# Softmax sums of the first attention taken by ACT, scores in two row tiles, and identity products in PE's waits

**Trace summary.** How to read it: one execution, slowest core, us unless ns; L and a number is a source line. 1 busy time by engine, 2 the same in 40 slices (tenths; PEclk the granted TensorE clock), 3 DMA queues, 4 the chain that set the end, 5 groups by cost and what they waited for, 6 DMA issues and landing times.

```text
span 159.3 us, 3900 instructions; the slowest of 8 cores (153.3 to 159.3 us)
## 1 busy us (share of the span) xinstructions
PE 127.9 (80%) x1575; PEld 93.8 (59%) x1575; DVE 84.2 (53%) x237; ACT 68.8 (43%) x226; POOL 63.7 (40%) x57
## 2 busy tenths in 40 slices
PE   6799956886899665266358939999999898999991
PEld 2476434463748444155357838877677676778650
DVE  1618998794693585222698893010002949491012
ACT  3036975932654221360000353948381827265410
POOL 6711902936919599169999960000000000000000
PEclk9999999999999999555558996999999999999999
DMA  5999999999999999999980064799999998000001
GB/s 120 253 274 277 325 202 339 352 327 354 333 348 356 335 343 352 337 337 354 331 302 12 4 228 107 274 274 300 327 325 343 335 331 329 16 0 4 0 0 66
DMA packets 6657, 39.14 MB, mean 246 GB/s; under 512 B 928, under 2 KB 1584, under 8 KB 2160
## 3 DMA queue, kind: packets, MB, share of 16 engines
q1 hardware_dynamic: 6640, 38.91, 74.9%
HBM read 38.64 MB, written 0.26 MB: 244 GB/s over the span
## 4 chain that ended last, share of the span: by engine, by line
PE 54%; DVE 20%; POOL 11%; issue 5%; ACT 4%; DMA 3%; DVEq 0%; SPq 0%; POOLq 0%
PE ps L1098 18%; PE ps L1082 15%; POOL ring L676 6%; DMA ring<-attn_w 3%; PE ps L447 3%; DVE region L919 2%; PE ps L1108 2%; PE ps L712 2%; PE ps L1010 2%; DVE m L918 2%; DVE xs L654 2%; PE ps L705 2%; PE ps L1058 2%; ACT ring L588 2%; POOL ring L386 2%
## 5 line engine op out<-in xcount | busy, mean ns | idle before, releaser
L676 POOL TENSOR_TENSOR ring<-ring 128x1024 bf16<-128x1024 f32 x20 | 37.1, 1893 | 3.3 <-DVE region L657 3.3
L1203 ACT ACTIVATE region<-ps,small 128x64 f32<-128x64 f32 x128 | 27.5, 343 | 7.2 <-PE ps L1082 7.1
L1098 PE MATMUL ps<-ring,region 128*64 128x256 f32 x256 | 29.2, 382 | 0.0
L1082 PE MATMUL ps<-region,ring 128*128 128x64 bf16 x768 | 25.6, 195 | 3.7 <-DVE region L956 2.5
L1082 PEld LDWEIGHTS ps<-region,ring 128*128 128x128 bf16 x768 | 24.2, 100 | 6.9 <-issue 4.1
L1098 PEld LDWEIGHTS ps<-ring,region 128*64 128x64 f32 x256 | 17.8, 137 | 9.6 <-issue 1.1
L1171 DVE SCALAR_TENSOR_TENSOR region<-ps,gsl,region 128x256 bf16<-128x256 f32 x8 | 3.9, 484 | 35.5 <-ACT region L1211 27.0
L676 DVE TENSOR_TENSOR ring<-ring 128x1024 bf16<-128x1024 f32 x12 | 15.4, 1370 | 0.0
L1194 ACT ACTIVATE region<-ps 128x512 bf16<-128x512 f32 x4 | 2.4, 610 | 23.1 <-PE ps L1058 23.1
L1211 ACT ACTIVATE region<-ps,gsl 128x256 bf16<-128x256 f32 x8 | 3.8, 473 | 17.8 <-PE ps L1098 17.8
L588 ACT ACTIVATE ring<-ring,nmax 128x120 f32<-128x120 f32 x32 | 10.0, 388 | 3.1 <-DVE nmax L506 3.1
(11 more groups left out here) (203 smaller groups left out, 216.6 us busy)
## 6 DMA issues: line engine op xcount, KB each, us to landing
ring<-experts SPq DMA_DIRECT2D x32, 1024.0 KB, 25.3
ring<-ffn_w SPq DMA_DIRECT2D x2, 1024.0 KB, 10.7
region<-attn_w SPq DMA_DIRECT2D x1, 1024.0 KB, 14.2
ring<-attn_w SPq DMA_DIRECT2D x2, 376.0 KB, 6.0
ring<-lora_b SPq DMA_DIRECT2D x4, 80.0 KB, 9.2
xs<-x SPq DMA_DIRECT2D x1, 256.0 KB, 3.0
ring<-attn_w SPq DMA_DIRECT2D x1, 256.0 KB, 5.5
out<-xs SPq DMA_DIRECT2D x2, 128.0 KB, 1.8
```

Of the source, the lines that this page charges most:

```text
L676: eng.tensor_tensor(w1b[s][:, k, :, 0], w1[s][:, k, :], w1b[s][:, k, :, 1], ALU.subtract).then_inc(done, 1)
L1082: last = pe.matmul(bank(e % 4)[:, j * CAP:j * CAP + CAP], w1b[s][:, k, j * P:j * P + P, t], xg[:, k, i, e, :], start=(k == 0 and (t, i) == ...
L1098: last = pe.matmul(bank(4 + r % 2)[CAP * i:CAP * i + CAP, 0:D], h[:, e % 4, j, :], w2[e % SLOTS][:, j, :], start=(j == 0), stop=(j == EF - 1),
L1203: last = act.activation(h[:, e % 4, j, :], bank(e % 4)[:, j * CAP:j * CAP + CAP], ACT.Gelu_apprx_tanh, bias=b1T[:, e, j:j + 1])
```

**Starting point.**

| what | before |
|---|---|
| median of 3 runs | 163.08 us |
| the profiled execution | 161.06 us, span of its slowest core 159.3 us |
| busy, share of the span | PE 80%, DVE 53%, ACT 43%, POOL 40% |
| end of the first attention (second half of x, L575) | 35.3 us |
| end of the FFN (second half of x, L665) | 53.1 us |
| maximum of the logits (L891) | 61.98 to 62.17 us |
| Sinkhorn rounds (L1010, L1018) | 67.7 to 76.1 us |
| DVE reciprocals of the sums (L522) | 1.75, 0.96 and 0.95 us |
| granted clock of PE | 1.00 up to 55 us, 0.97 in 55 to 65, 0.50 in 65 to 82, 0.85 in 82 to 92, 0.79 in 92 to 100, 1.00 after |

**Computes.**

```python
x = x + tanh(g_xattn[0]) * attention0(layernorm(x), ctx, mask)      # 16 heads of 16, softmax over 120 keys, Wout
x = x + tanh(g_ffn[0])   * ffn0(layernorm(x))                       # weights quantised to 8 bits, + LoRA, exact gelu
x = x + tanh(g_xattn[1]) * attention1(layernorm(x), ctx)            # one head of 256
x = x + tanh(g_ffn[1])   * moe(layernorm(x))                        # 16 experts, 256 -> 1024 -> 256
# quantised: scale = max|w| / 127;  clip(round(w / scale), -128, 127) * scale
# moe: logits = (x @ gate_query.T) / exp(log_temp); six Sinkhorn rounds; each expert takes its 32 best tokens,
#      y = gelu(x_e @ w1 + b1) @ w2 + b2;  out[token] += gate * y
```

**Change tried.**

- The exponentials give the softmax sums as they go (`accum_out` on ACT). DVE inverts the small table of sums, ACT widens the reciprocals to 16 columns a head, PE turns them by a product with the identity, ACT copies them to SBUF, and DVE multiplies. The half-ones products go, and the weighted values are taken in single chunks.
- A chunk's scores are two products of 64 rows into two PSUM banks instead of one of 128 rows.
- `keep_busy` issues identity products in PE's waits: in the attention, between the layers, and in each Sinkhorn round.
- Quantising clips no more: two passes on POOL instead of three. One of DVE's searches for the greatest weight and the scale of the second matrix move past the attention. The FFN's bias is added before the second quantising, and its input is split per k.
- The root's epsilon is added by POOL; the gate of the second attention is put on V by ACT, not on the reciprocals by DVE.
- POOL splits 3 halves instead of 5 before the fourth layer norm, and 15 after it.
- The second expert's products no longer wait for the gates' sums and the scaled b2; the third's and fourth's do, and the second expert's gelu.

```diff
@@ PE, first attention
-                pe.matmul(bank(SB[c % 3], 4 * C), qT[:, g // 2, n * P:n * P + P], kbd[:, g // 2, g % 2::2, :],
-                                  start=True, stop=True).then_inc(s_mm, 1)
+                for i in range(2):
+                    rows = slice(64 * i, 64 * i + 64)
+                    at = g % 2 + 4 * i
+                    last = pe.matmul(bank(SB[n][i], 2 * C), qT[rows, g // 2, n * P:n * P + P], kbd[rows, g // 2, at:at + 3:2, :],
+                                     start=True, stop=True, tile_position=(64 * i, 0))
+                last.then_inc(s_mm, 1)
...
             def transposed(c):
-                pe.wait_ge(s_exp, 4 * (c + 1))
                 if c >= 2:
                     probs_copied(pe, c - 2)
+                if 2 <= c <= 6:
+                    keep_busy(pe, 2, 2 + c % 2, 2)
+                pe.wait_ge(s_exp, 4 * (c + 1))
...
+            def reciprocals_spread(m, n):
+
+                pe.wait_ge(rinv_ready, 4 * m + 3 + n)
+                pe.matmul(bank(RB[m][n])[:, D + n * P:D + n * P + P],
+                          rinv_rows[:, n, m * HM:m * HM + HM, :].rearrange("p h a -> p (h a)"),
+                          ident[:, :], start=True, stop=True).then_inc(rden_mm, 1)
...
+        def keep_busy(pe, times, to=5, wide=1):
+
+            for _ in range(times):
+                pe.matmul(bank(to, wide * P), identb[:, :], identb[:, :].unsqueeze(1).broadcast_to([P, wide, P]), start=True, stop=True)
@@ DVE and ACT, first attention
-                rden = xn[:, m, lo:hi]
-                dve.reciprocal(rden, bank(4 + m)[:, S + lo:S + hi]).then_inc(rden_ready, 1)
...
+                dve.reciprocal(rinv[:, n, at:at + HM - 1:2], sums[:, n, at:at + HM - 1:2]).then_inc(inverted_sums, 1)
...
                     act.activation(Pr[:, c % 2, i, :], Sm[:, c % 2, i, :], ACT.Exp,
-                                            bias=nmax[:, c % 2, i:i + 1], scale=-1.0).then_inc(s_exp, 1)
+                                            bias=nmax[:, c % 2, i:i + 1], scale=-1.0,
+                                   accum_out=sums[:, c % 2, heads(c // 2)[i]:heads(c // 2)[i] + 1]).then_inc(s_exp, 1)
...
+                act.activation(rinv_rows[:, n, at:at + HM - 1:2, :],
+                               rinv[:, n, at:at + HM - 1:2].unsqueeze(2).broadcast_to([P, 4, A]), ACT.Copy).then_inc(rinv_ready, 1)
@@ POOL
-                pool.tensor_scalar(w, w, ROUND + 127.0, ROUND - 128.0, ALU.min, ALU.max).then_inc(done, 1)
-                pool.wait_ge(done, 2)
...
-            pool.wait_ge(xn_ready[1], NT)
+            pool.wait_ge(bias_added, 2)
             quantised(1, wpj, wpjb[:, :, :, 1], pj_step)
...
-        SPLIT = (0, 2, 7, KT * SLOTS)
+        SPLIT = (0, 2, 5, KT * SLOTS)
@@ second attention and router
-            dve.tensor_scalar(ri1[:, :], ri1[:, :], scal[:, 1:2], None, ALU.mult).then_inc(rec1, 1)
-            dve.wait_ge(rec1, 2)
...
-            keep_busy(pe, 10)
+            keep_busy(pe, 3, 5, 2)
             pe_transposed(pe, x_attn1, xs, 3, 1)
-            keep_busy(pe, 12)
+            keep_busy(pe, 6, 5, 2)
...
+            keep_busy(pe, 7, 5, 2)
             pe.wait_ge(tn_ready, NT)
...
+            keep_busy(pe, 10, 5, 2)
             pe.wait_ge(kt_ready, 1)
...
                 last.then_inc(u_mm, 1)
+                keep_busy(pe, 2, 4, 2)
...
                     last.then_inc(w_mm, 1)
+                    keep_busy(pe, 2, 4, 2)
@@ PE, experts, in first(e)
-                if e == 1:
-                    pe.wait_ge(route_dve, STEPS["sums_read"])
-                    pe.wait_ge(inverse_sums, 1)
+                if e == 2:
                     pe.wait_ge(affm_ready, 2)
                 if e == 3:
                     pe.wait_ge(g_ready, 4 * NT)
+                    pe.wait_ge(inverse_sums, 1)
+                    pe.wait_ge(route_dve, STEPS["sums_read"])
```

More of the change, by code:

```diff
@@ L114, in build @@
         wpj = ffn[:, KT * FF:].rearrange("p (f d) -> p f d", f=FT)
-        COPY_DVE = (3, 7)
-        SB = (0, 1, 6)
+        COPY_DVE = (0, 2)
+        SB = ((0, 1), (6, 7))
+        PV = ((4, 4), (5, 4))
+        RB = ((5, 5), (7, 2))
+        rinv_rows = region[:, 5120:5120 + NT * D].rearrange("p (n h a) -> p n h a", n=NT, h=H)
         WARMUP = 9
@@ L160, in build @@
         N_SMALL = 4
-        consts, zeros_set, absmax4, gaps_set = signal("consts"), signal("zeros_set"), signal("absmax4"), signal("gaps_set")
+        consts, zeros_set, gaps_set = signal("consts"), signal("zeros_set"), signal("gaps_set")
+        absmax4, inverted_sums, rinv_ready, rden_mm, rden_copied = (signal(n) for n in (
+            "absmax4", "inverted_sums", "rinv_ready", "rden_mm", "rden_copied"))
         gates_ready = signal("gates_ready")
@@ L171, in build @@
             "s_mm", "s_masked", "s_exp", "pT_mm", "pT_act", "pT_dve", "pv_mm"))
-        rden_ready, att_ready, wo_mm, x_attn0 = (signal(n) for n in ("rden_ready", "att_ready", "wo_mm", "x_attn0"))
+        att_ready, wo_mm, x_attn0 = (signal(n) for n in ("att_ready", "wo_mm", "x_attn0"))
         k1_mm, k1_ready, v1_mm, v1_ready, m1_mm, m1_ready = (signal(n) for n in (
@@ L275, in pool_rstd @@
         def pool_rstd(pool, L):
+            pool.wait_ge(ln_stat[L], 2 * NT)
+            pool.tensor_scalar(vpe[:, :], mv[:, :, 1], EPS, 1.0, ALU.add, ALU.mult).then_inc(ln_stat[L], 1)
             pool.wait_ge(ln_stat[L], 2 * NT + 1)
@@ L320, in dve_scale_spread @@
             dve.wait_ge(scale_mm, i + 1)
-            dve.tensor_copy(wsc[:, 1:3, i], bank(7)[:, D + P:D + P + 2]).then_inc(step_size, 1)
-            dve.tensor_scalar(wsc[:, 0, i:i + 1], bank(7)[:, D + P + 1:D + P + 2], 2.0, None, ALU.mult).then_inc(step_size, 1)
+            dve.tensor_copy(wsc[:, 1:3, i], bank(AB[i])[:, D + P:D + P + 2]).then_inc(step_size, 1)
+            dve.tensor_scalar(wsc[:, 0, i:i + 1], bank(AB[i])[:, D + P + 1:D + P + 2], 2.0, None, ALU.mult).then_inc(step_size, 1)
         def pe_absmaxT(pe, i):
             pe.wait_ge(absmax, i + 1)
-            pe.transpose(bank(7)[0:1, D:D + P], wmx[:, i:i + 1], ident[:, :]).then_inc(absmaxT_mm, 1)
+            pe.transpose(bank(AB[i])[0:1, D:D + P], wmx[:, i:i + 1], ident[:, :]).then_inc(absmaxT_mm, 1)
         def pe_scale_spread(pe, i):
             pe.wait_ge(scale_row, 3 * i + 3)
-            pe.matmul(bank(7)[:, D + P:D + P + 2], ones[0:1, 0:P], wsc[0:1, 1:3, i], start=True, stop=True).then_inc(scale_mm, 1)
+            pe.matmul(bank(AB[i])[:, D + P:D + P + 2], ones[0:1, 0:P], wsc[0:1, 1:3, i], start=True, stop=True).then_inc(scale_mm, 1)
         def probs_copied(eng, c):
@@ L412, in transposed, with weighted @@
                 last.then_inc(pT_mm, 1)
-            def weighted(g):
+            def weighted(g, n):
                 m, odd = g // 2, g % 2
                 if g == 0:
-                    pe.wait_ge(v0_ready, 1)
+                    pe.wait_ge(kbd_ready, 2)
                     pe.wait_ge(consts, CONSTS_LATER)
[L421 to L428, removed]
-                last.then_inc(pv_mm, 1)
+                if g == 2 and n == 0:
+                    pe.wait_ge(rden_copied, 1)
+                if g == 2 and n == 1:
+                    pe.wait_ge(att_ready, 1)
+                probs_copied(pe, 2 * g + n)
+                for i, hd in enumerate(heads(g)):
+                    last = pe.matmul(bank(PV[m][n])[32 * i:32 * i + 32, n * P:n * P + P], Vpad[0:C, hd, :],
+                                     PT[0:C, g % 2, i, n * P:n * P + P], start=(odd == 0 and (m == 1 or n == 0)), stop=(odd == 1 and (m == 1 or n == 1)),
+                                     tile_position=(0, 32 * i))
+                last.then_inc(pv_mm, 1)
+            def reciprocals_spread(m, n):
[3 more added lines that the diff above has]
+                          ident[:, :], start=True, stop=True).then_inc(rden_mm, 1)
             def project(to, cols, w, xT_, n_free):
@@ L460, in _ @@
             scores(1)
-            scores(2)
             pe.wait_ge(ld_early2, 16)
             for k in range(KT):
-                last = pe.matmul(bank(7)[0:C, 0:D], ctxT[:, k, :], wv0T[:, k, :], start=(k == 0), stop=(k == KT - 1))
+                last = pe.matmul(bank(3)[0:C, 0:D], ctxT[:, k, :], wv0T[:, k, :], start=(k == 0), stop=(k == KT - 1))
             last.then_inc(v0_mm, 1)
             for c in range(CHUNKS):
-                if c + 3 < CHUNKS:
-                    scores(c + 3)
-                transposed(c)
-                if c >= 2 and c % 2 == 0:
-                    weighted(c // 2 - 1)
-                if c == 2:
+                if c == 1:
+                    pe.wait_ge(v0_ready, 1)
@@ new lines, in _ @@
+                if c == 7:
+                    pe.wait_ge(att_ready, 1)
+                    pe.wait_ge(ld_attn1, 16)
+                    pe.wait_ge(s_masked, 4 * 7)
+                    for n in range(NT):
+                        pe.matmul(bank(n)[:, 0:D], attT[:, 0, n * P:n * P + P], wout0T[:, 0, :], start=True, stop=False)
```

(110 more changed lines are left out.)

66 lines of the change are left out of this document (34 added, 32 removed).

**Predicted.** The prediction took the kernel as one dependent chain through five stages, each term read where its chain waits: +1.5 - 1.5 - 3 - 1 - 3.5 = -7.5 us, giving 155.5 us, range 151 to 160.5.

**After the run.** Faster: a run takes 3.4% less time than it did.

The changed kernel takes 156.84 us (median of 4 runs, 156.61 to 157.71); against the kernel before, run beside it, the ratio is 0.9659 (95% interval 0.9576 to 0.9743). It is faster, and inside the range of the forecast, 155.5 us (151 to 160.5). Some executions of every kernel are slower on one die; the medians are of all runs, the ratios leave such runs out. The profiled execution took 156.61 us; the span of its slowest core, core 1, is 154.8 us.

A forecast was written before the change was run, and what follows sets the result against it.

The forecast's parts named there:

- First attention: First attention stage: ACT's added sum reads, widenings and copies outweigh the DVE reciprocals removed at the end; +1.5 us.
- ACT becomes the pacer: First attention: sum reads add about 3 us to ACT, widenings and copies about 3 more, so ACT sets the pace.
- FFN: FFN stage: the bias addition (2.88 us beside POOL) moves ahead of the quantising and POOL loses a pass; -1.5 us.
- Before the routing: Ahead of the router: three POOL subtractions instead of five let the normalised logits start near 61.6, not 64.61 us; -3 us.
- Sinkhorn: Sinkhorn rounds: identity products should hold the granted clock above 0.50, but sit between short steps; -1 us.
- Gathers: Start of the experts: the second expert's 2.5 us wait goes and its products need not slow to 2.39 us; -3.5 us.

**Why the prediction was right in its total and wrong in its parts.**

The kernel got faster (156.84 us, ratio 0.9659) for two reasons. The larger is POOL's new split, three of its subtractions ahead of the fourth layer norm's root instead of five: it brought the normalised logits forward, from 12.00 to 8.77 us after x of the FFN, and with them the clock held into Sinkhorn. With the old split alone put back the kernel took 161.16 us and the logits came after 12.47 us; the ratio to the kernel before was 0.9997 (0.9908 to 1.0086). The other is the first attention, which lost 2.3 us of 24.8 on the median core and 1.7 on cores whose clock held, because reciprocals left its end: three of them put back on DVE as extra work cost 1.7 us. More would have come, but POOL's subtractions hold the gates back at the start of the experts; with its last four halves started after the gates, same work, the kernel took 154.32 us.

**First attention, forecast +1.5 us, measured -2.3: wrong in sign.** The step was "ACT becomes the pacer", with 3 us of sum reads and 3 us of widenings and copies against 3.7 us of reciprocals. The reads do keep ACT 0.09 us longer each (one exponential to the next 0.38 us instead of 0.29), but ACT had waited for DVE's maxima between chunks and took more than half of this in: without the reads the stage was only 1.2 us shorter. I counted a busy time of an engine that still had idle time as path. The stage comes apart at the end of the last exponential. On the cores whose clock held through the attention (four before, six after) the part ahead of it took 17.7 us before and 17.8 after; the part behind it fell from 6.6 to 4.8 us, and with the three reciprocals put back it took 6.5. So the whole gain there, 1.7 us (24.3 to 22.6), lies behind the chunks, where the reciprocals stood. The rest of the 2.3 us is the clock: on the other cores it fell for 3.4 or 6.8 us within the stage, which cost 0.8 to 2.6 us, four times before and twice after; no run shows why. Without the sum reads the part with the chunks took 16.4 us, so something else of the change saved there about what the reads cost. No run tells whether that was the score tiles, the single-chunk weighting or the products with half-ones that went.

**FFN, forecast -1.5 us, measured +0.9: wrong in sign.** The addition of the bias did leave POOL's shadow (2.88 us before, 0.69 after, from the timeline of either kernel). But the same change moved the second matrix' scale behind the attention, so POOL's last pass ended at 46.27 instead of 44.60 us on the profiled cores (11.1 instead of 9.3 us after the attention's x) and stalled the next DVE operation in its way, two splits of h with 3.20 us. Without that pass the stage took 17.08 us, 0.2 less than the 17.32 of the kernel before: so even without the stall the 1.5 us were not there.

**Before the routing, forecast -3 us: right**, 3.2 us with the second attention, by the mechanism named. The subtractions ahead of the root fell from 9.25 to 5.55 us, and DVE's scaling of the reciprocals, which took 1.89 us beside POOL, is gone.

**Sinkhorn, forecast -1 us, measured -0.2: the term was mis-sized.** The step was that identity products in the rounds hold the clock. The clock did hold longer: on all cores it fell 5.0 to 7.6 us behind the first normalised logits, where it had fallen between 3.2 us ahead of them and 1.3 behind. But that took the sooner logits and not the products in the rounds: with the old split and all the products it fell between 2.2 us ahead and 0.9 behind, and with the products inside the rounds taken out it fell 4.3 to 7.5 us behind. Whether the products ahead of the rounds have a part in it no run shows. On the profiled core PE was busy 3.00 of 3.00 us from 68 to 71, and the granted clock there was 0.57, then 0.50. At the full clock a round takes 1.25 us with them or without; at the half clock two of them take 0.54 us where PE has 0.25 us to wait, and a round takes 2.02 instead of 1.59 us. Without them the stage took 10.68 instead of 11.72 us.

**Gathers, forecast -3.5 us, measured +0.6: wrong.** The step was that the 2.5 us wait of the second expert goes. It went, and with it put back alone the kernel took 157.23 us, hardly more. The wait had moved to the next thing that needs DVE's results, the placing of the gates, where PE waited 1.4 to 2.5 us, and what sets those results is POOL. On the four cores that waited over 2 us the clock fell once more for 3.4 us, and the stage took 14.6 to 15.0 us instead of 12.6 to 12.7. With POOL's last four halves after the gates the clock did not fall there, and all eight cores took 11.0. On every core of the changed kernel, and of the ones with this wait put back or the rounds' products taken out, the gates were split 0.5 to 0.7 us after POOL's last subtraction ended. What the route had gained ahead ran into this; moreover two of POOL's halves had been moved behind the logits. I had read a 2.17 us scaling in the trace as a cost of that scaling, when alone it takes 0.34 us.

The Trainium skill, page "SBUF — State Buffer", section "Who interferes with whom", says that VectorE and GpSimd share one pair of ports, that a copy, cast or tensor_scalar in a two-port mode contends with GpSimd for it, an operation with two SBUF inputs with GpSimd's reads, and that the loser waits for the whole instruction. This case agrees: the tensor_scalar of 16x256 took 2.05 us instead of 0.34, the cast of 128x32 1.81 instead of 0.18, both out of SBUF (in which mode they ran no trace shows), while the one-hots, with one input in PSUM, kept their 0.4 us beside the same subtractions.

The misses partly cancelled: the attention's surprise of -3.8 us (from +1.5 to -2.3) paid for more than half of +2.4 in the FFN and +4.1 at the gathers. A total inside the range was in part luck, and does not say that the sum was understood.

Left open: DVE's first maximum came 0.36 us later after the affinities (0.87 to 1.23 us, and 0.87 again with the sum reads left out), and the stage from the first w2 product to the end 0.7 us sooner (53.0 to 54.5 us over the cores, 53.4 to 54.8 before). No run was made for either, nor for the score tiles or the identity products outside Sinkhorn alone.

**What to carry to other kernels.**

When a small DVE operation takes 1 to 2 us beside a busy POOL, price the POOL instruction that it waits for, not the operation; then ask what else of DVE stands in that shadow, since the stall moves on to the next one until POOL's work itself moves. Before a removed wait is credited, look for the second wait behind it that ends at the same time. Serial work at the end of a stage counts in full, work added to an engine with idle time between chunks only in part; and a filler product belongs where its time fits the wait at the lower clock too, and a trace must show that it holds the clock there.

**What the runs showed of the hardware that I had not expected.**

- The clock fell under a busy PE: in the Sinkhorn rounds with identity products PE was busy 2.95 of 3 us at a granted clock of 1.00 (65 to 68 us) and 3.00 of 3 us in the next three, where it was 0.57.
- Moving the root 3.7 us later cost a further 1.9 us in Sinkhorn on the median core: PE waited longer, the clock fell ahead of the rounds, and on four cores they took 2.01 us each from the first to the last.
- In the changed kernel a wait of 2.3 to 2.5 us of PE at the start of the experts came with a fall of the clock for 3.4 us on the same four cores; with waits of 1.4 to 1.5 us it held.
- A read of ACT's accumulator shows 0.19 us, of which 0.09 us stays between two exponentials of 120 columns.
